# Row normalisation of the first table moved from VectorE to ScalarE, in a two-layer GNN and expert kernel

## The edit

VectorE no longer writes the normalised rows. It makes a shift of -mean times rstd for each row of a chunk, in one operation; ScalarE then computes rstd times x plus shift, one activation for each tile, and gives the word to the store. ScalarE does this ahead of its first index casts. `acc`, `X` and the stores are as before.

```diff
+        shift = sb("shift", [P, NT], F32, early_stages)
...
         def _(act):
+
+            for c in range(CHUNKS):
+
+                act.wait_ge(s["table0_shift"], c + 1)
+                for t in range(c * CT, (c + 1) * CT):
+                    normed = nc.scalar.activation(acc[:, t, 0:D], X[:, t, :], ACT.Identity, bias=shift[:, t:t + 1],
+                                                  scale=rstd[:, t:t + 1])
+                normed.then_inc(s["table0_normed"], 1)
 
             act.wait_ge(s["edges_in"], 64)
             act.wait_ge(s["edges_ready"], 1)
...
                 if c >= 1:
                     dve.wait_ge(s["table0_rstd"], c)
-                    for t in range((c - 1) * CT, c * CT):
-                        v.tensor_scalar(acc[:, t, 0:D], X[:, t, :], mv[:, t, 0:1], rstd[:, t:t + 1],
-                                        ALU.subtract, ALU.mult)
-                    dve.drain().then_inc(s["table0_normed"], 1)
+                    tiles = slice((c - 1) * CT, c * CT)
+                    v.scalar_tensor_tensor(out=shift[:, tiles], in0=mv[:, tiles, 0], scalar=-1.0, in1=rstd[:, tiles],
+                                           op0=ALU.mult, op1=ALU.mult).then_inc(s["table0_shift"], 1)
```

More of the change, by code:

```diff
@@ L260, in gnn_ffn_two_layers @@
         s = {n: sem(n) for n in (
-            "consts consts2 dst_in edges_in edges_ready turns_ready range_ready range_out range_in dst_cast dst_out table0_stats table0_rstd "
+            "consts consts2 dst_in edges_in edges_ready turns_ready range_ready range_out range_in dst_cast dst_out table0_shift table0_stats table0_rstd "
             "table0_normed table0_out "
```

## The computation

```python
def _layernorm(x, axis=-1, eps=1e-05):
    m = jnp.mean(x, axis=axis, keepdims=True)
    v = jnp.var(x, axis=axis, keepdims=True)
    return (x - m) / jnp.sqrt(v + eps)

def _L0_gnn_ref(x, edge_src, edge_dst, edge_val, weight):
    msgs = x[edge_src] * edge_val[:, None]
    agg = jax.ops.segment_sum(msgs, edge_dst, num_segments=x.shape[0])
    return agg @ weight

x = x + _L0_gnn_ref(_layernorm(x, axis=-1), src, dst, edge_weight, L0_gnn_weight)
...
```

## Baseline

| what | value |
|---|---|
| median of three runs | 5312.96 us |
| the profiled execution, its own time | 5308.9 us |
| its span in the trace | 5307.1 us |
| PE busy | 3849.6 us (73%) |
| DVE busy | 2446.7 us (46%) |
| ACT busy | 1478.7 us (28%) |
| POOL busy | 3165.5 us (60%) |
| table stores | 5 of 1280 KB |
| destination list store | 392 KB |

### Its profile

One profiled execution on the slowest core, in us unless ns is written; L12 is line 12 of the kernel. 1 busy time (PEld: TensorE's weight loads), 2 busy tenths in 40 slices (PEclk: granted clock), 3 DMA queues, 4 the chain that ended last, 5 costly groups with the idle time before them and its releaser, 6 DMA issues.

```text
span 5307.1 us, 73268 instructions
## 1 busy us (share of the span) xinstructions
PE 3849.6 (73%) x16470; PEld 3018.7 (57%) x16471; DVE 2446.7 (46%) x8664; ACT 1478.7 (28%) x3726; POOL 3165.5 (60%) x3309
## 2 busy tenths in 40 slices
PE   2655555556555555799999478898988988988886
PEld 1434444344343434566666357777777777777675
DVE  7455555455555555222222444454454454454421
ACT  1433343434333333222222012122122222122221
POOL 5777777777776774000000377777777777777344
PEclk9776677777676777899999789999999999999898
DMA  6344444444443432212211533344344343343222
GB/s 198 113 129 129 136 127 128 121 137 127 126 135 110 135 122 81 74 75 76 77 73 71 173 109 115 115 118 116 114 118 118 111 119 115 114 117 115 58 56 44
DMA packets 250556, 589.79 MB, mean 111 GB/s; under 512 B 60345, under 2 KB 113091, under 8 KB 243750
## 3 DMA queue, kind: packets, MB, share of 16 engines
q0 software_dynamic: 159744, 423.83, 28.3%
q1 hardware_dynamic: 70376, 139.85, 7.3%
q10 hardware_dynamic: 20000, 21.50, 1.2%
HBM read 499.61 MB, written 85.34 MB: 110 GB/s over the span
## 4 chain that ended last, share of the span: by engine, by line
PE 34%; issue 18%; POOL 17%; DVE 14%; DVEq 8%; DMA 6%; ACT 2%; POOLq 0%; ACTq 0%; SPq 0%
POOL G L294 17%; PE bank L460 9%; PE bank L1118 6%; PE bank L1161 4%; PE bank L1102 3%; DMA out_dram<-G,S 3%; PE bank L1091 3%; PE bank L1150 3%; DVE S L331 3%; DVE acc L363 2%; DMA G<-table,idx_slot 2%; DVEq L470 1%; DVE dst_hot L543 1%; PE bank L1041 1%; ACT G L314 1%
## 5 line engine op out<-in xcount | busy, mean ns | idle before, releaser
L294 POOL DMA_INDIRECT G<-table,idx_slot x3136 | 2991.7, 954 | 1067.6 <-issue 947.5
L460 PE MATMUL bank<-G,S 128*128 128x264 f32 (+1 forms) x6272 | 1737.6, 434 | 491.1 <-ACT G L314 191.6
L460 PEld LDWEIGHTS bank<-G,S 128*128 128x128 f32 x6272 | 1336.4, 217 | 802.0 <-issue 280.5
L314 ACT ACTIVATE G<-G,edge_val 128x256 f32<-128x256 f32 x1568 | 665.5, 496 | 0.0
L363 DVE SCALAR_TENSOR_TENSOR acc<-bank,marks_t,acc 128x264 f32 (+1 forms) x784 | 382.1, 487 | 567.1 <-PE bank L460 301.1
L709 POOL TENSOR_TENSOR ln_rs<-ln_ve,minus_half 128x2 f32<-128x2 f32 x50 | 34.8, 697 | 826.1 <-DVE ln_ve L1606 826.1
L1161 PE MATMUL bank<-wx,qh 128*128 128x256 f32 x2048 | 480.6, 389 | 5.9 <-DVE acc L1741 4.4
L559 PE MATMUL bank<-inv_win,dst_hot 128*128 128x24 bf16 x1568 | 110.7, 186 | 514.5 <-DVE dst_hot L543 507.2
L1150 PE MATMUL bank<-qT,wx 128*128 128x256 f32 x2048 | 470.8, 383 | 0.0
L334 DVE TENSOR_SCALAR S<-iota,lane_t,val_t 128x128 f32<-128x128 f32 x1568 | 441.6, 358 | 10.8 <-issue 3.2
L1161 PEld LDWEIGHTS bank<-wx,qh 128*128 128x128 f32 x2048 | 397.7, 196 | 65.4 <-issue 9.0
(11 more groups left out here) (285 smaller groups left out, 3382.4 us busy)
## 6 DMA issues: line engine op xcount, KB each, us to landing
table<-Y SPq DMA_DIRECT2D x200, 256.0 KB, 2.0
G<-table,idx_slot POOLq DMA_INDIRECT x3136, 2.8
wx<-dst_dram SPq DMA_DIRECT2D x45, 1024.0 KB, 5.6
wx<-in_W ACTq DMA_DIRECT2D x16, 512.0 KB, 13.7
wx<-in_x SPq DMA_DIRECT2D x5, 1280.0 KB, 13.3
table<-acc SPq DMA_DIRECT2D x5, 1280.0 KB, 6.2
x_dram<-wx SPq DMA_DIRECT2D x25, 256.0 KB, 2.2
dst_hot<-x_dram SPq DMA_DIRECT2D x25, 256.0 KB, 2.8
```

The lines of the kernel that those rows point to most:

```text
L294: pool.indirect_dma_start(G[:, k, j, 0:D], None, table[:, :], bass.IndirectOffsetOnAxis(ap=idx_slot[:, k, j:j + 1], axis=0),).then_inc(gat ...
L314: last = nc.scalar.activation(G0[:, k, j, 0:D], G0[:, k, j, 0:D], ACT.Copy, scale=edge_val[:, bass.ds(g * 4 + j, 1)])
L460: mm = pe.matmul(bank[k % BANKS][:, 0:width], S[:, k % HOTS, j, :], G[:, k, j, 0:width], start=(j == 0), stop=(j == 3))
```

## Measured

New time over old: 0.9944, so faster.

The change took the kernel from 5312.99 us (six runs, 5311.55 to 5315.85) to 5282.34 us (six runs, 5280.64 to 5286.78): a ratio of 0.9944, 95% interval 0.9933 to 0.9956. The profiled execution took 5281.7 us with a span of 5279.9 us, 27.2 us less than the span before.

The account below looks back on a forecast made before the run. The prediction took GpSimd's gathers to pace the first layer and the stores to hold the first gather. VectorE's 16.7 us saving would bring that gather only 2.5 to 3.5 us sooner, giving 5310 us, within 5304 to 5316.

Parts of the forecast that it names:

- the setup: Before the first gather: stores without a gap end near 55 to 56 us, first gather 2.5 to 3.5 us sooner.
- ScalarE's pace: Setup normalising on ScalarE: 0.43 us a tile, 4.3 us a chunk, ending near 44 us, before the queue needs it.
- TensorE's earlier start: Start of the first layer: list making and clearing end some 14 us earlier, but this frees GpSimd from nothing.
- the 2024 us: First graph layer: the time that GpSimd's 1568 gathers were said to fill.
- what counts is how much earlier the first gather starts; that shift should pass through to the end: First gather to kernel end: GpSimd paces the first layer, so a start 2.5 to 3.5 us sooner passes through.
- 53.9 us of waits for TensorE: First graph layer: the only part of GpSimd's idle time between gathers that is a wait for TensorE.
- the range: Whole kernel: 5304 to 5316 us around the predicted 5310 us.
- a change of phase between GpSimd and TensorE: First layer: the earlier start could raise the 53.9 us of waits by about 11 us, giving 5321 us.

## Review

### Why the prediction was wrong

**What was right: the setup.** The prediction said that the stores, not VectorE, hold the first gather, that they would run without a gap to 55 or 56 us, and that the first gather would come 2.5 to 3.5 us sooner, at 57 to 58 us. Measured were traffic until about 56.5 us and a first gather at 58.72 us, 1.8 us sooner, so a little less than forecast. It also said that ScalarE's pace is of no matter; it ended at 45.7 us (0.49 us a tile instead of 0.43), ahead of the queue. And it said that TensorE's earlier start frees GpSimd from nothing. That held: with the change in place but the length of VectorE's program put back by 50 instructions that never execute, the first add came at 85.89 us instead of 100.97, and the kernel took 5310.98 us against 5310.65 us for the kernel before (ratio 1.0003, 0.9993 to 1.0013). So the work that the change moves was worth nothing that these runs can measure; the interval leaves room for the 1.8 us. One reading was a little off: the 2024 us that the prediction gave to the gathers hold 13.2 us of idle time ahead of the first one, and from the first gather to the last it was 2010.0 us.

**The step that failed: "what counts is how much earlier the first gather starts; that shift should pass through to the end".** Its ground was that GpSimd paces the first layer with only 53.9 us of waits for TensorE. It took the turns behind the setup as unchanged (a turn is 32 gathers, once round the ring of eight groups), so it put any change of VectorE's waits there at nothing, and it took GpSimd as the only clock. Both were off. The main cause of the 30.65 us, from 5312.99 to 5282.34 us, is the place of VectorE's later instructions in its program. The change takes 50 instructions out ahead of them, and VectorE's waits between the turns of the first layer, which end on nothing that the trace shows, fell from 303.2 to 257.7 us. Put back with instructions that a branch jumps over, they were 302.1 us and the gain was gone. With the kernel before moved by 206 such instructions, which is 256 less the 50, they were 256.6 us and the kernel took 5287.66 us instead of 5310.65 (ratio 0.9961, 0.9947 to 0.9975), with no work moved at all. The moved kernel gained a little less than the change, 23.0 us, and began its gathers 3.1 us later than the kernel before.

**How the waits reach the end.** Two turns are 64 gathers, which GpSimd at its own pace starts in 80.4 us (398 gathers in the 500 us from 160 us on, in both kernels). VectorE was slower than that before the change: the copy that follows its long wait began at 414.96 us and, five pairs of turns later, at 823.92 us, which is 81.8 us a pair. After the change five pairs took 80.6 us each (410.88 to 813.64 us). The surplus of each pair adds to a backlog, which the ring of eight groups hides until it is full. This fits that the gathers do not differ until 660 us and that GpSimd waits later: from the 961st to the 1153rd gather, three pairs, it went 246.2 us before (82.1 a pair) and 241.9 us after (80.6), and the pair of turns with GpSimd's longest wait took 96.0 us before and 87.9 us after. That longest wait, in the timelines of before, of after, and of the change with the old length:

```profile
1662.74 0.94 POOL L294 DMA_INDIRECT G<-table,idx_slot  x1 [13.98 <-PE bank L460]
```

```profile
1644.48 0.94 POOL L295 DMA_INDIRECT G<-table,idx_slot  x1 [6.71 <-PE bank L461]
```

```profile
1660.86 0.95 POOL L295 DMA_INDIRECT G<-table,idx_slot  x1 [13.80 <-PE bank L461]
```

So 45.5 us less of waiting on VectorE became 20.8 us in the gathers and 3.8 us behind the last one; the rest, by this account, only shortened a backlog that GpSimd had not met.

**What the range left out.** The way to a slower time that the prediction named was a change of phase between GpSimd and TensorE that raises the 53.9 us by 11 us. The 53.9 us did move, but down, to 22.6 us, and the range reached only 6 us below the forecast on that side. The reading of the 53.9 us could have warned: they were 67 waits among 392 groups, a sign that both sides take about the same time, and then 45.5 us less on VectorE, 0.9 us a turn on the mean of 49 turns, counts.

**What stays open.** That instructions which never execute change these waits shows that the place of the program sets them; that VectorE is waiting for its own instructions to be fetched is argued, though the traces come close. The queue that carries instructions moved 310 packets before, 317 with the old length put back and 317 in the kernel before with ScalarE's program made 50 longer, against 298 after the change and 287 with the moved kernel. The difference shows in VectorE's long waits, 22 of 5.7 us or more, in the main at the start of every second turn. In each of the 22 the queue moved one packet of 8 KB fewer where the waits are shorter: 71 in all before and with the old length put back, 49 after the change and with the moved kernel. These are its lines (packets, MB, share) for the wait at one same turn: before (487.68 to 496.91 us), after the change (482.00 to 490.25 us), the change with the old length (485.28 to 494.43 us) and the moved kernel (487.00 to 495.43 us).

```profile
q14 instruction: 3, 0.02, 0.9%
```

```profile
q14 instruction: 2, 0.02, 0.6%
```

```profile
q14 instruction: 3, 0.02, 1.0%
```

```profile
q14 instruction: 2, 0.02, 0.5%
```

### What to carry to other kernels

An edit that adds or removes instructions also moves all code behind it on that engine. In a kernel with loops and branches this alone was worth 23 us of 5311 here, while the work that was moved brought nothing that could be measured. Before a gain or loss of half a per cent is credited to an edit, put the old length back with a block that a branch jumps over, or move the old kernel by the same amount, and compare the waits that the trace puts down to "issue" in code that the diff does not touch. Where two engines take nearly the same time for a turn behind a ring of buffers, look at the time of a turn on both sides, not at the one with the most busy time.

### What was not expected of the hardware

Fifty instructions less ahead of a loop made the long wait at every second turn or so about 1 us shorter (9.22 to 8.25 us at the turn shown), with one instruction packet fewer in it. VectorE's three kinds of wait between turns came to 303.2, 302.1 and 302.0 us in the three profiles with its program at the old place, and to 257.7 and 256.6 us in the two others. The effect is steady enough to look like the effect of an edit.
